# A fused decoder layer: row maxima added by one-hot matmuls, loads over two queues, VectorE normalises

## The chip, the cores and the metric

One Trainium2 chip, all 8 of its cores. Each core takes 8 of the 64 sequences and runs the same program on them; no core talks to another. The time is that of the slowest core, in microseconds (us), for one whole execution. Engines are called as the profile calls them: PE (TensorE matmuls) and PEld (its weight loads), DVE (VectorE), ACT (ScalarE), POOL (GpSimd), SP (SyncE, which here only issues DMAs). Each engine works through its own instructions strictly in the order of the program.

## The reference, cut to what matters

```
x = x + attn(layernorm(x))        # 16 heads of 8, RoPE, ALiBi, causal; 64 x 128 x 128
x = x + xattn(layernorm(x), ctx)  # one head over 120 context rows, two lengths masked
x = x + ffn(layernorm(x))         # router: 4 of 16 experts, plus 2 shared experts

# attn
q = rope(x @ wq.T); k = rope(x @ wk.T); v = x @ wv.T
scores = q k^T / sqrt(8) + slope[h] * (j - i);  causal mask;  softmax;  @ v
out = out @ out_w.T + out_b
# ffn, every expert computed for every token
y[e] = (silu(x @ gate_w[e]) * (x @ up_w[e])) @ down_w[e]
out = sum_e combine[t, e] * y[e] + shared experts
```

## The kernel before, in words

The core's 8 sequences (batches 0 to 7) form four quarters of two batches (for the projections) and two chunks of four (for the experts). The scores of a batch are made in four units of four heads, so there are 32 units, 0 to 31; unit i belongs to batch i // 4.

Everything on an engine runs in an order written out by hand as a table of steps: `TENSOR_ORDER`, `VECTOR_ORDER`, `SCALAR_ORDER`, `POOL_ORDER`. A step is a name and a number: `T.5` is step T of unit 5, `C3.1` step C3 of batch 1. SP's order is plain code. The steps that matter here:

- A0, N1: mean and variance of a quarter of x (DVE; POOL adds epsilon and takes the power -1/2), and its normalised rows (DVE, line 597). A1: transpose on PE. AQ, AK, AV: projections on PE, and RoPE on DVE (lines 627 to 633).
- A3, A4, B3, B4: q and k are split into three bf16 parts each (ACT copies, POOL subtracts for q, DVE for k). SP's `stack(h)` then copies six pairs of parts by DMA into `stacks[h]`, the operand of all score matmuls of quarter h: 64 rows of a causal mask, six groups of 8 rows of parts, and 8 bias rows. The mask rows are filled by ACT and DVE (step FL, four per quarter), the bias rows by a DMA (`bias(h)`).
- S: four score matmuls of 120 rows into the bank pS, whose row maxima DVE takes (line 647) into `mx`. There is one bank, so S of the next unit waits for DVE.
- M: after four S of a batch POOL doubles `mx`, PE transposes it, ACT and DVE split the maxima into `nm` (32 x 128 bf16). MD: ACT issues a DMA that writes `nm` into two rows of the stack, and from then on the same matmul gives the scores less their maximum.
- T: four matmuls into the bank pT with the operands the other way round (scores transposed, maximum taken off); ACT takes the exponential (line 515) into PT. V: PT times the values. U, C1 to C3: normalise by the row sums, output projection, residual x1. VW: the context times its output weights, twice for the whole core.
- N2, C4 to C7: layer norm and cross attention of a batch; N3: the third layer norm. For N2 and N3 POOL does all three operations: epsilon (line 384), power (386), normalise (389).
- L3, R, K: transposes of a chunk, router. E and F: the expert matmuls (E: gate and up in three passes each, F: down), 18 experts for each chunk; DVE, ACT and POOL follow each of them (lines 741 and 747, 555 and 571, 464). W: the gate and up weights are split into two parts (ACT and POOL) before the first E.
- MK: the mask of the cross attention, eight operations on POOL. XB, XW: biases added to the residuals on POOL.

So the span falls into: the start up to the first T; a stretch in which chunk 0 passes through attention and cross attention, with part of chunk 1; and, from L3.0 on, the experts, with the rest of chunk 1 laid in between.

Of the kernel before, what the change touches and what calls it, by code (L numbers as in the profile page):

```python
# [20 lines left out]
BF16 = mybir.dt.bfloat16  # L21
I32 = mybir.dt.int32
ALU = mybir.AluOpType
# [10 lines left out]
QB = 2  # L34
# [30 lines left out]
WARM = 15  # L65
THIRDS = 3

def steps(table):
# [17 lines left out]
    FL.2 A0.0 A0.1 N1.0 FL.3 FL.6 N1.1 AQ.0 AK.0 A3.0 A0.2 A0.3 A4.0 N1.2 AQ.1 N1.3 AK.1 AQ.2 AK.2 FL.7 S.0 A3.1 S.1 FL.8 S.2 A4.1 S.3 A3.2 S.4 M.0  # L86
    S.5 FL.10 S.6 S.7 AK.3 S.8 M.1 S.9 S.10 A4.2 S.11 AQ.3 S.12 C1.0 S.13 A3.3 S.14 M.2 C3.0 S.15 S.16 A4.3 S.17 M.3 C1.1 S.18 C5.0 S.19 C3.1 FL.12
# [99 lines left out]
def decoder(nc, x, ctxT, lens, q_side, k_side, late, rows, gate, up, down, mask_rows, bias_rows, out):  # L187
# [4 lines left out]
    with ctx:  # L192
# [829 lines left out]
```

## Time and profile before

| | |
|---|---|
| median of 2 runs | 209.72 us (208.49 to 210.95) |
| the profiled execution | 208.29 us |
| its span, on core 5, the slowest | 206.2 us |
| spans of the 8 cores | 200.9 to 206.2 us |
| busy on core 5 | PE 168.1 us, DVE 129.2, ACT 122.8, POOL 113.9 |

The profile is of one execution, on its slowest core. The time of an execution is 2.1 us more than the span of that core.

### The profile page before, as it was taken

The numbers are of one execution on the slowest core, as the hardware profiler recorded it, in microseconds if no ns is written. First come the engines' busy times: TensorE is split into PE (matmuls) and PEld (weight loads), VectorE is DVE, ScalarE is ACT, GpSimd is POOL, SyncE is SP. The second block draws the span as 40 slices with busy tenths as digits, with TensorE's granted clock in tenths as the row PEclk, the third lists the DMA queues.
The fourth block names the chain that finished last, engine by engine and source line by source line (L and its number), as shares of the span: only waits on it lengthen the run. The fifth ranks groups of instructions, "written<-read, shape, count | busy, mean of one in ns | idle before, by whom it ended". The sixth has DMA issues, their size and how long they took to land.

```text
span 206.2 us, 3718 instructions; the slowest of 8 cores (200.9 to 206.2 us)
## 1 busy us (share of the span) xinstructions
PE 168.1 (82%) x1239; PEld 131.9 (64%) x1239; DVE 129.2 (63%) x334; ACT 122.8 (60%) x305; POOL 113.9 (55%) x153
## 2 busy tenths in 40 slices
PE   8595748296676959888899998989699699999980
PEld 6364537153464736566578886877588589889870
DVE  1558785359746755578666663865399965756550
ACT  6448765247735756464568686757555158768752
POOL 3514171843475998733236847677933308375664
PEclk9858888859958995899999999999999799999997
DMA  4603657724612520000000000000000100000001
GB/s 106 155 0 92 151 146 167 243 58 116 220 29 59 170 107 3 2 3 3 2 0 5 0 0 3 0 2 0 3 0 2 51 0 3 0 0 2 3 0 51
DMA packets 10594, 10.09 MB, mean 49 GB/s; under 512 B 1904, under 2 KB 9904, under 8 KB 10160
## 3 DMA queue, kind: packets, MB, share of 16 engines
q1 hardware_dynamic: 10304, 9.79, 17.5%
q8 instruction: 10, 0.16, 0.3%
q10 hardware_dynamic: 272, 0.07, 0.1%
q14 instruction: 8, 0.07, 0.1%
HBM read 6.12 MB, written 0.52 MB: 32 GB/s over the span
## 4 chain that ended last, share of the span: by engine, by line
PE 54%; DMA 12%; POOL 11%; DVE 8%; issue 5%; ACT 4%; SPq 3%; POOLq 1%; DVEq 0%; ACTq 0%
PE pY L930 9%; DMA stacks<-nm 6%; PE pT L833 4%; PE pV L930 4%; DMA ctxs<-ctxT_dram 4%; PE pV L847 3%; PE pX L752 3%; POOL rstd L386 3%; PE pH L917 3%; PE pU L917 2%; PE pH L918 2%; PE pH L919 2%; PE pU L919 2%; PE pU L918 2%; DMA xl<-x_dram 2%
## 5 line engine op out<-in xcount | busy, mean ns | idle before, releaser
L464 POOL TENSOR_TENSOR xw<-kr,xw 128x512 f32<-128x512 f32 x18 | 23.1, 1283 | 25.6 <-ACT kr L571 25.1
L647 DVE TENSOR_REDUCE mx<-pS 128x4 f32<-128x512 f32 x32 | 22.0, 687 | 16.2 <-PE pS L812 15.9
L464 POOL TENSOR_TENSOR xw<-qr,xw 128x512 f32<-128x512 f32 x18 | 23.1, 1283 | 11.9 <-ACT qr L571 6.4
L930 PEld LDWEIGHTS pY<-w_d,xn1T 128*128 128x128 f32 x216 | 27.5, 191 | 2.8 <-issue 1.0
L515 ACT ACTIVATE PT<-pT 128x512 f32<-128x512 f32 x32 | 19.1, 597 | 17.1 <-PE pT L833 15.3
L741 DVE SCALAR_TENSOR_TENSOR th<-th,pH 128x512 f32<-128x512 f32 x27 | 18.5, 686 | 16.9 <-ACT th L555 16.8
L930 PE MATMUL pY<-w_d,xn1T 128*128 128x128 f32 x216 | 28.9, 276 | 0.0
L555 ACT ACTIVATE th<-pH 128x512 f32<-128x512 f32 x27 | 16.3, 605 | 9.3 <-PE pH L919 9.2
L812 PE MATMUL pS<-stacks 120*128 120x128 bf16 x128 | 15.1, 251 | 7.1 <-DVE mx L647 6.4
L833 PE MATMUL pT<-stacks 120*128 120x128 bf16 x128 | 14.7, 247 | 6.5 <-DMA stacks<-nm 5.1
L747 DVE SCALAR_TENSOR_TENSOR xn1T<-th,pU 128x512 f32<-128x512 f32 x27 | 18.5, 686 | 1.6 <-PE pY L930 0.7
L571 ACT ACTIVATE qr<-pY,comb 128x128 f32<-128x128 f32 x56 | 16.0, 375 | 4.7 <-PE pY L930 4.7
L384 POOL TENSOR_SCALAR mv<-mv 128x1 f32<-128x1 f32 (+1 forms) x20 | 4.9, 247 | 24.7 <-DVE mv L592 24.7
L812 PEld LDWEIGHTS pS<-stacks 120*128 120x128 bf16 x128 | 10.3, 115 | 11.1 <-DVE mx L647 8.2
L833 PEld LDWEIGHTS pT<-stacks 120*128 120x128 bf16 x128 | 9.6, 110 | 11.1 <-DMA stacks<-nm 5.6
L475 ACT ACTIVATE stacks<-mask_sb 64x2048 bf16<-64x2048 bf16 x8 | 15.1, 1898 | 0.9 <-DMA mask_sb<-mask_rows_dram 0.9
L847 PE MATMUL pV<-PT,Vs 128*9 128x128 f32 x256 | 13.3, 291 | 1.5 <-ACT PT L515 1.3
L386 POOL TENSOR_TENSOR rstd<-mv,mhalf 128x1 f32<-128x1 f32 (+1 forms) x20 | 13.6, 680 | 1.7
L917 PE MATMUL pH<-x3h,gate_l 128*128 128x512 f32 x27 | 12.8, 475 | 0.1
L571 ACT ACTIVATE kr<-pY,comb 128x128 f32<-128x128 f32 x36 | 10.3, 371 | 4.3 <-PE pY L930 4.3
L930 PE MATMUL pV<-w_d,xn1T 128*128 128x128 f32 x72 | 10.6, 295 | 2.5 <-DVE xn1T L747 2.5
L930 PEld LDWEIGHTS pV<-w_d,xn1T 128*128 128x128 f32 x72 | 9.9, 206 | 3.3 <-DVE xn1T L747 2.9
(173 smaller groups left out, 404.6 us busy)
## 6 DMA issues: line engine op xcount, KB each, us to landing
stacks<-split SPq DMA_DIRECT2D x24, 128.0 KB
gate_raw<-gate_dram SPq DMA_DIRECT2D x1, 1152.0 KB, 8.0
up_raw<-up_dram SPq DMA_DIRECT2D x1, 1152.0 KB, 7.8
w_d<-down_dram SPq DMA_DIRECT2D x1, 1152.0 KB, 6.2
xl<-x_dram SPq DMA_DIRECT2D x4, 128.0 KB, 5.0
stacks<-bias_rows_dram SPq DMA_DIRECT2D x4, 128.0 KB
out_dram<-xw SPq DMA_DIRECT2D x2, 256.0 KB, 2.2
ctxs<-ctxT_dram SPq DMA_DIRECT2D x1, 480.0 KB, 7.3
```

The lines of the kernel that those rows point to most:

```text
L386: pool.tensor_tensor(dst, var, mhalf[:, 0:var.shape[1]], ALU.pow).then_inc(signal, 1)
L464: pool.tensor_tensor(so_far, yw[i % 2], so_far, ALU.add).then_inc(s.acc_ok, 1)
L515: act.activation(PT[:, i % 2, :], pT[:, :], ACT.Exp).then_inc(s.p_ok, 1)
L571: last = act.activation(yw[i % 2][:, q, :], bank[:, q * SEQ:(q + 1) * SEQ], ACT.Copy, scale=comb[:, m, q, e:e + 1])
L647: dve.reduce_max(mx[:, b % 2, u * HU:(u + 1) * HU], pS[:, :].rearrange("p (j k) -> p j k", j=HU), AX.X).then_inc(s.mx_ok, 1)
L741: dve.scalar_tensor_tensor(act_a[:, i % 2, :], th[:, i % 2, :], 1.0, H_BANK[SECOND[i]][:, :], ALU.add, ALU.mult).then_inc(s.a_ok, 1)
L747: dve.scalar_tensor_tensor(gb[:, i % 2, :], act_a[:, i % 2, :], 0.5, U_BANK[SECOND[i]][:, :], ALU.mult, ALU.mult).then_inc(s.g_ok, 1)
L812: last = pe.matmul(pS[:, j * SEQ:(j + 1) * SEQ], Qs[b // QB][0:ROWS, h, seq], Ks[b // QB][0:ROWS, h, seq], start=True, stop=True)
L833: last = pe.matmul(pT[:, j * SEQ:(j + 1) * SEQ], Ks[b // QB][0:ROWS, h, seq], Qs[b // QB][0:ROWS, h, seq], start=True, stop=True)
L847: last = pe.matmul(pV[j * TILE:j * TILE + VC, u * SEQ:(u + 1) * SEQ], Vs[:, b // NB, b % NB, u * HU + j, :], PT[:, i % 2, j * SEQ:(j + 1) ...
L917: pe.matmul(bank, lo[:, e, :], x3h[:, m], start=True, stop=False)
L930: last = pe.matmul(Y_BANK[SECOND[i]][:, q * SEQ:(q + 1) * SEQ], gb[:, i % 2, q * SEQ:(q + 1) * SEQ], w_d[:, e, :], start=True, stop=True)
```

## The change

For batches 0 to 3 (chunk 0) the maxima no longer go into the stack by DMA. Instead each of the four matmuls of a T unit is preceded by one that adds them in PSUM: the moving operand is `nm` (32 x 128), the stationary one a column of `of_head`, a 32 x 16 table with a one for each head, broadcast to 128 columns. `of_head` is made once on POOL (step XK). Batches 4 to 7 keep the DMA. As the stack of quarter 0 is no longer written to, quarter 3 uses it again, so there are three stacked operands, 12 fills and 3 bias DMAs, where there were 16 and 4; `stack(3)` waits for the last T of quarter 0.

The loads are in another order: x of quarter 0 first, the columns of the q and k constants that the first matmuls need on ACT's queue, the others on SP's, and lengths, context and the late constants ahead of `stack(0)`. DVE normalises in N2 and N3, and adds epsilon for the first quarter. The kmask operations are steps of their own, one for each batch. All four tables are new; VW.0 and VW.1 now stand ahead of the first S, and the C steps of chunk 1 go mostly in pairs of batches.

```
-            sp.dma_start(mask_sb[:, :, :], mask_rows).then_inc(s.mask_in, 16)
-            sp.dma_start(xl[:, quarter(0), :], x_c[0]).then_inc(s.x_in[0], 16)
-            sp.dma_start(q_sb[:, :], q_side).then_inc(s.q_in, 16)
-            sp.dma_start(xl[:, quarter(1), :], x_c[1]).then_inc(s.x_in[1], 16)
-            sp.dma_start(k_sb[:, :], k_side).then_inc(s.k_in, 16)
+            load(0)
+            sp.dma_start(mask_sb[:, :, :], mask_rows).then_inc(s.mask_in, 16)
+            load(1)
+            sp.dma_start(q_sb[:, FIRST_Q:], q_side[:, FIRST_Q:]).then_inc(s.qb_in, 16)
+            sp.dma_start(k_sb[:, FIRST_K:], k_side[:, FIRST_K:]).then_inc(s.kb_in, 16)
             bias(0)
...
+            act.dma_start(q_sb[:, 0:FIRST_Q], q_side[:, 0:FIRST_Q]).then_inc(s.qa_in, 16)
+            act.dma_start(k_sb[:, 0:FIRST_K], k_side[:, 0:FIRST_K]).then_inc(s.ka_in, 16)
...
+                if h >= BUFFERS:
+                    sp.wait_ge(s.t_ps, (h - BUFFERS + 1) * QUARTER_UNITS)
...
                 if step == "N2":
                     pool.wait_ge(s.var2_ok, i + 1)
                     rstd_of(rstd[:, g:g + 1], mv[:, g, 1:2], s.rstd2_ok)
-                    pool.wait_ge(s.rstd2_ok, i + 1)
-                    normalise(xn2[:, g], x1[:, i, :], mv[:, g], rstd[:, g:g + 1], s.xn2_ok)
...
+                if step == "N2":
+                    dve.wait_ge(s.rstd2_ok, i + 1)
+                    normalise(xn2[:, one], x1[:, i:i + 1], mv[:, one], rstd[:, one], s.xn2_ok)
...
                 if step == "T":
-                    if u == 0:
-                        pe.wait_ge(s.nm_in[b % 2], 16 * (b // 2 + 1))
+                    if u == 0 and b < BY_CHOICE:
+                        pe.wait_ge(s.nm_ok, b + 1)
+                        if b == 0:
+                            pe.wait_ge(s.of_head_ok, 1)
+                    elif u == 0:
+                        pe.wait_ge(s.nm_in[b % 2], 16 * ((b - BY_CHOICE) // 2 + 1))
...
+                        if b < BY_CHOICE:
+
+                            pe.matmul(cols, of_head[:, h:h + 1].broadcast_to([2 * HEADS, SEQ]), nm[:, b % 2, :], start=True, stop=False)
+                        last = pe.matmul(cols, Ks[b // QB][0:ROWS, h, seq], Qs[b // QB][0:ROWS, h, seq], start=b >= BY_CHOICE, stop=True)
```

PE, from the fifth S unit to the first T unit. Names: pS is the bank of S, pT that of T, pX<-late_sb,ctxs is VW, pY and pU<-xn1T are the projections of quarter 3, pX<-q_sb,mx is the transpose of the maxima, pH<-k_sb,xn1T is AV. Before:

```order
L812 MATMUL pS<-stacks 128x128 x4
L825 MATMUL pX<-q_sb,mx 32x128
L812 MATMUL pS<-stacks 128x128 x4
L802 MATMUL pX<-late_sb,ctxs 120x128 x4
L812 MATMUL pS<-stacks 128x128 x4
L785 MATMUL pY<-xn1T,k_sb 128x256
L786 MATMUL pY<-xn1T,k_sb 128x256
L812 MATMUL pS<-stacks 128x128 x4
L785 MATMUL pU<-xn1T,q_sb 128x256
L786 MATMUL pU<-xn1T,q_sb 128x256
L825 MATMUL pX<-q_sb,mx 32x128
L833 MATMUL pT<-stacks 128x128 x4
```

The same place after:

```order
L836 MATMUL pS<-stacks 128x128 x8
L806 MATMUL pU<-xn1T,q_sb 128x256
L807 MATMUL pU<-xn1T,q_sb 128x256
L836 MATMUL pS<-stacks 128x128 x4
L849 MATMUL pX<-q_sb,mx 32x128
L815 MATMUL pH<-k_sb,xn1T 128x128 x2
L836 MATMUL pS<-stacks 128x128 x4
L864 MATMUL pT<-nm,of_head 128x128
L865 MATMUL pT<-stacks 128x128
L864 MATMUL pT<-nm,of_head 128x128
L865 MATMUL pT<-stacks 128x128
```

The first T unit stood behind eight S units and the second transpose of maxima; now it stands behind six S units and the first transpose, each of its four matmuls has another ahead of it, VW is gone from this place, and the projections of quarter 3 have moved up.

SP, the DMAs from the start to the first copies of parts (stacks<-split). Before:

```order
L343 DMA mask_sb<-mask_rows_dram 64x256
L344 DMA xl<-x_dram 128x2x128
L345 DMA q_sb<-q_side_dram 128x640
L346 DMA xl<-x_dram 128x2x128
L347 DMA k_sb<-k_side_dram 128x640
L333 DMA stacks<-bias_rows_dram 8x8192
L350 DMA xl<-x_dram 128x2x128 x2
L341 DMA stacks<-split 8x16x512
L341 DMA stacks<-split 8x32x256 x5
```

After:

```order
L352 DMA xl<-x_dram 128x2x128
L355 DMA mask_sb<-mask_rows_dram 64x256
L352 DMA xl<-x_dram 128x2x128
L357 DMA q_sb<-q_side_dram 128x256
L358 DMA k_sb<-k_side_dram 128x384
L339 DMA stacks<-bias_rows_dram 8x8192
L352 DMA xl<-x_dram 128x2x128 x2
L362 DMA len_i<-lens_dram 128x8
L363 DMA ctxs<-ctxT_dram 128x8x120
L364 DMA late_sb<-late_dram 128x410
L349 DMA stacks<-split 8x16x512
```

The lengths, the context and the late constants stood behind the copies of quarter 0 and now stand ahead of them; 384 columns of the q constants and 256 of the k constants have gone to ACT's queue.

DVE, in the first chunk's experts (th and xn1T are the two operations of an expert, x<-pX,xl with its two statistics is C3, sm,smax is C5). Before:

```order
L741 SCALAR_TENSOR_TENSOR th<-th,pH 128x512
L747 SCALAR_TENSOR_TENSOR xn1T<-th,pU 128x512
L676 ISA sm,smax<-pX,kmask 128x120
L676 ISA smax 128x1
L741 SCALAR_TENSOR_TENSOR th<-th,pH 128x512
L747 SCALAR_TENSOR_TENSOR xn1T<-th,pU 128x512
L665 TENSOR_TENSOR x<-pX,xl 128x128
L589 BN_STATS stats<-x 128x6
L592 BN_AGGR mv<-stats 128x2
```

After:

```order
L681 TENSOR_TENSOR x<-pX,xl 128x128
L597 BN_STATS stats<-x 128x6
L600 BN_AGGR mv<-stats 128x2
L762 SCALAR_TENSOR_TENSOR th<-th,pH 128x512
L768 SCALAR_TENSOR_TENSOR xn1T<-th,pU 128x512
L608 TENSOR_SCALAR xn<-x,mv,rstd 128x128 x2
L762 SCALAR_TENSOR_TENSOR th<-th,pH 128x512
L768 SCALAR_TENSOR_TENSOR xn1T<-th,pU 128x512
```

The two normalisations of a pair of batches (line 608) now stand on DVE between two experts, behind statistics that went by one expert earlier, and wait there for POOL's power.

## Rows read from the trace of the kernel before

**Rows 1.** The page's first line and its list of busy times.

```profile
span 206.2 us, 3718 instructions; the slowest of 8 cores (200.9 to 206.2 us)
PE 168.1 (82%) x1239; PEld 131.9 (64%) x1239; DVE 129.2 (63%) x334; ACT 122.8 (60%) x305; POOL 113.9 (55%) x153
```

**Rows 2.** By stretch: us, busy PE, PEld, DVE, ACT, POOL, PEclk, DMA share, GB/s.

```profile
0.00:24.50 24.50, 17.66 (x53) 13.26 (x53) 13.99 (x46) 15.76 (x17) 8.42 (x20) 0.79 0.43 101
24.50:41.40 16.90, 8.84 (x60) 6.44 (x60) 10.52 (x21) 7.89 (x14) 8.75 (x14) 0.84 0.64 179
41.40:87.50 46.10, 36.57 (x394) 24.71 (x394) 29.58 (x75) 26.00 (x61) 31.59 (x50) 0.80 0.29 85
87.50:198.30 110.80, 102.79 (x717) 85.67 (x718) 73.76 (x192) 70.27 (x205) 61.32 (x68) 0.98 0.01 4
```

**Rows 3.** The chain that ended last, in order of time: start, us, what.

```profile
22.65 7.34 DMA ctxs<-ctxT_dram
30.04 2.06 PE pX L802 x8
33.52 7.86 DMA stacks<-nm
53.17 4.68 DMA stacks<-nm
84.97 0.33 PE pT L833 x4
```

**Rows 4.** Timeline, the start: start, us, engine, line, what, idle before.

```profile
7.33 0.48 DVE L589 BATCH_NORM_STATS2 stats<-xl 128x6 f32<-128x128 f32 x2 [1.60 <-DMA xl<-x_dram]
8.02 0.57 DVE L597 TENSOR_SCALAR xn<-xl,mv,rstd 128x128 f32<-128x128 f32 x2
24.52 0.40 PE L812 MATMUL pS<-stacks 120*128 120x128 bf16 x4 [0.70 <-DMA stacks<-split]
25.85 0.68 DVE L647 TENSOR_REDUCE mx<-pS 128x4 f32<-128x512 f32 x1
```

**Rows 5.** First normalisation to first row maximum: us, DVE busy, PEclk, DMA share, GB/s.

```profile
8.02:25.85 17.83, 13.23 (x41) 0.71 0.34 78
```

**Rows 6.** Timeline, around the first T unit.

```profile
33.17 0.33 DVE L654 SCALAR_TENSOR_TENSOR nm<-high,late_sb,pX 32x128 bf16<-32x128 bf16 x1
41.43 0.61 PE L833 MATMUL pT<-stacks 120*128 120x128 bf16 x4 [4.02 <-DMA stacks<-nm]
```

**Rows 7.** PE's waits from 41.43 to 87.5: us, times, longest.

```profile
PE pT L833 <- DMA stacks<-nm: 5.1, 2, 4.0
PE pS L812 <- DVE mx L647: 2.8, 4, 1.4
PE pX L752 <- POOL xn L389: 2.4, 3, 1.3
```

**Rows 8.** Groups, normalisations and an expert's addition: busy, mean ns, idle before.

```profile
L389 POOL TENSOR_SCALAR xn<-x,mv,rstd 128x128 f32<-128x128 f32 x8 | 6.5, 806 | 0.8
L597 DVE TENSOR_SCALAR xn<-xl,mv,rstd 128x128 f32<-128x128 f32 x8 | 2.7, 380 | 0.8 <-POOL rstd L386 0.8
L464 POOL TENSOR_TENSOR xw<-kr,xw 128x512 f32<-128x512 f32 x18 | 23.1, 1283 | 25.6 <-ACT kr L571 25.1
```

**Rows 9.** PE's waits from 87.5 to 198.3.

```profile
PE pV L930 <- DVE xn1T L747: 1.9, 1, 1.9
PE pX L752 <- POOL x L389: 1.7, 1, 1.7
PE pX L752 <- POOL xn L389: 1.2, 2, 0.6
```

**Rows 10.** Timeline, a DVE operation beside a long POOL one, and its like without.

```profile
47.84 1.82 POOL L436 TENSOR_TENSOR gate_l<-gate_raw,gate_h 128x768 fp32r<-128x768 f32 x1 [0.24 <-ACT gate_h L469]
48.03 1.90 DVE L633 TENSOR_TENSOR qr<-qr,rope_b 128x256 f32<-128x256 f32 x1
14.48 0.42 DVE L633 TENSOR_TENSOR kr<-kr,rope_b 128x256 f32<-128x256 f32 x1
```

More of the change, by code:

```diff
@@ L65 @@
 WARM = 15
+BUFFERS = 3
+BY_CHOICE = 4
+FIRST_Q, FIRST_K = 384, 256
 THIRDS = 3
@@ L109 @@
+    F.19 F.20 F.21 F.22 F.23 F.24 F.25 F.26 F.27 F.28 F.29 F.30 F.31 F.32 F.33 F.34 F.35
 """)
@@ L127, in __init__ @@
         self.x_in = [sem(f"x_in{c}") for c in range(QUARTERS)]
-        self.q_in, self.k_in, self.rows_in, self.late_in = (sem(f"{n}_in") for n in ("q", "k", "rows", "late"))
+        self.qa_in, self.qb_in, self.ka_in, self.kb_in = (sem(f"{n}_in") for n in ("qa", "qb", "ka", "kb"))
+        self.rows_in, self.late_in = sem("rows_in"), sem("late_in")
         self.c_in, self.gate_in, self.up_in, self.down_in = sem("c_in"), sem("gate_in"), sem("up_in"), sem("down_in")
@@ L291, in decoder @@
         block = ctx.enter_context(nc.Block())
-        STACKED = 16 * (1 + len(PAIRS))
+        STACKED = [16 * (len(PAIRS) + int(h < BUFFERS)) for h in range(QUARTERS)]
         def group_rows(g):
@@ new lines, in _ @@
+            load(2)
+            load(3)
+            sp.dma_start(len_i[:, :], lens.unsqueeze(0).broadcast_to([128, BATCH])).then_inc(s.c_in, 16)
+            sp.dma_start(ctxs[:, :, :], ctxT.rearrange("b d k -> d b k")).then_inc(s.c_in, 16)
+            sp.dma_start(late_sb[:, :], late).then_inc(s.late_in, 16)
+            stack(0)
+            bias(1)
+            sp.dma_start(rows_sb[:, :], rows.unsqueeze(0).broadcast_to([128, rows.shape[0]])).then_inc(s.rows_in, 16)
+            stack(1)
+            bias(2)
@@ L367, in _ @@
+            sp.dma_start(gate_raw[:, :, :], gate).then_inc(s.gate_in, 16)
+            stack(2)
+            sp.dma_start(up_raw[:, :, :], up).then_inc(s.up_in, 16)
+            stack(3)
+            sp.dma_start(w_d[:, :, :], down).then_inc(s.down_in, 16)
             for m in range(CHUNKS):
@@ L379, in _, with rstd_of @@
             sums = [0]
[L381 to L385 removed]
+            def rstd_of(dst, var, signal, added=False):
+                if not added:
+                    sums[0] += 1
+                    pool.tensor_scalar(var, var, EPS, None, ALU.add).then_inc(s.eps_ok, 1)
+                    pool.wait_ge(s.eps_ok, sums[0])
                 pool.tensor_tensor(dst, var, mhalf[:, 0:var.shape[1]], ALU.pow).then_inc(signal, 1)
[L388 to L389 removed]
             for step, i in POOL_ORDER:
@@ L592, in moments @@
                     last = dve.bn_aggr(mean_var[:, q, :], st[:, q, :])
+                if add:
+                    link(last)
+                    last = dve.tensor_scalar(mean_var[:, :, 1], mean_var[:, :, 1], EPS, None, ALU.add)
                 last.then_inc(signal, 1)
@@ L612, in _ @@
                         dve.wait_ge(s.xn1_ok, h - 1)
-                    moments(xl[:, quarter(h)], stats1[:, g], mv1[:, g], s.var1_ok)
+                    moments(xl[:, quarter(h)], stats1[:, g], mv1[:, g], s.var1_ok, add=h == 0)
                 if step == "N1":
```

139 lines of the change are left out of this document (64 added, 75 removed).

## The prediction

> **What bounds the kernel now.** I read the page's busy times first: PE is busy for 168.1 of 206.2 us, far more than any other engine [rows 1], so the questions are where its 38 us of idleness lie and how much of the rest is work that must be done anyway. The busy times by stretch answer that [rows 2]. I cut the span at three places: 24.5 (the first S unit), 41.4 (the first T unit) and 87.5 (L3.0, the transposes ahead of the experts). From 87.5 to 198.3 PE is busy for 102.79 of 110.80 us at a granted clock of 0.98: this is a fixed mass of work, and it ends where it ends only because it begins at 87.5. Ahead of that PE is idle for 6.8 us in the first stretch, 8.1 in the second, 9.5 in the third, and its clock is only 0.79 to 0.84 of full. So the end of the kernel is, nearly one for one, the time of L3.0 plus what PE has left, and the change must be judged by when L3.0 starts and by what the experts' stretch gains or loses.
>
> The chain of work that ended last [rows 3] names what holds L3.0 back: the context's load of 7.34 us, VW behind it with 2.06 us at a slow clock, then the DMA of the maxima, 7.86 us from its issue to the first T unit, and once more 4.68 us for a later batch. The timeline shows the first of them in place [rows 6]: `nm` is ready at 33.50 (33.17 + 0.33), the first T unit starts at 41.43, and PE has nothing to do for 4.02 us of it. This DMA is 8 KB; it is slow because it shares the rings with other traffic: the stretch 24.5 to 41.4 moves 179 GB/s with the DMA engines 64% busy, the highest of the four [rows 2].
>
> **Part 1, the start up to the first T.** The first S unit starts on PE at 24.52, but its row maximum only at 25.85 [rows 4], since DVE is not yet through with its own list. Between its first normalisation at 8.02 and that maximum DVE is busy for 13.23 of 17.83 us [rows 5]. So DVE's list ahead of S.0 sets the time, and it can shrink at most by its 4.6 us of idleness. The change adds to this list a fill and a subtraction of k (about 0.65 and 0.42 us) and the addition of epsilon, and takes nothing away. What it gives is an earlier start: the second quarter's x is there at 7.33 [rows 4], and both statistics stand ahead of the first normalisation. It moves up by one place on SP, and the constants that stood ahead of it are now on another queue, beside it. I take 1.0 us earlier for S.0's maximum, with bounds of 0 (the bytes ahead of x are the same as before, and the DVE list is longer by 1.1) and 3 (the idle time mostly gone, since the copies of parts need not wait for AV and the steps are in a better order).
>
> On the two queues the Trainium skill (DMA: Bandwidth & Descriptors, "Issuing engines are not separate DMA queues") says that DMAs from different engines run on the same 16 DMA engines and interleave, and that only the issue time is saved. By that rule I would expect the low half of this term, about 0.5 us, and a forecast later by 0.5 us; no row of the kernel before has two queues loading at once at the start.
>
> From S.0's maximum to `nm` takes 33.50 - 25.85 = 7.65 us before [rows 4, 6]. In it VW.0's 2.06 us stand on PE [rows 3]; they go, and the projections AK.3 and AQ.3 of quarter 3 come instead, four matmuls of 256 columns of about the same weight. I leave 7.65. VW itself now stands ahead of S.0, where PE is idle for 6.8 us [rows 2], so I cost it at nothing; if the context's load (7.34 us from its issue [rows 3]) were late there, VW would hold S.0. It is issued some 15 us earlier than before, so this has room. Then T.0 needs no DMA. AV.2 and S.5 stand between M.0 and T.0, and S.5 needs the maximum of S.4, some 0.6 us behind `nm`. So T.0 starts at 33.5 - 1.0 + 0.6 = 33.1 instead of 41.43: **8.3 us earlier**, bounds 6 and 10.5.
>
> **Part 2, from T.0 to L3.0**, 46.10 us before, of which PE is busy 36.57 [rows 2].
> Added: 16 T units get four more matmuls each. A T unit of four takes 0.33 us of PE's time at the full clock (at 84.97 in [rows 3]) and 0.61 us at the slow clock [rows 6]. No row shows a stationary operand broadcast from one column over 32 rows; I take it as a matmul like the ones beside it, since it streams the same 128 columns, and at the mixed clock 0.42 for four: 16 x 0.42 = +6.7 us. Bounds: half of that (3.4), if the weight load hides better, and 16 x 0.61 = 9.8 us. Also two S units and one T unit more stand in this stretch, and one AV less: +0.7.
> Removed: the second wait for the maxima, 5.1 - 4.0 = 1.1 us, and the waits for POOL's normalise, 2.4 us [rows 7]. POOL is busy for 31.59 of these 46.10 us [rows 2]; it loses eight normalises of 0.806 us [rows 8] and most of the kmask operations, while DVE gains eight of about 0.34 (0.380 with disturbed ones [rows 8]), 3 us on an engine busy 64%. Of the 2.8 us for which PE waits for row maxima [rows 7] I take off half, since the added matmuls fill just those gaps. Together -4.9.
> The clock: 0.80 granted means that PE spent about 40% of the stretch at 1.2 GHz instead of 2.4. The stall of 4 us before the first T precedes the slow units (0.61 us each) at its start. With the stalls gone I take 0.85 in place of 0.80 on the 44 us of work that there are now: 44 x (1 - 0.80/0.85) = -2.6. Bounds: 0, and -6 at a clock of 0.93.
> Sum: +6.7 + 0.7 - 4.9 - 2.6 = **-0.1**, I write 0, with bounds of -6 and +5.
> Three buffers: `stack(3)` waits for T.7. Its last copies need the parts of quarter 3, which come from steps behind T.11, so the wait is never the last. Nobody queues behind it on SP but the down weights, needed only by F.0. The six copies lie well ahead of S.24, as before. ACT loses two fills and four DMA issues; it was 56% busy here, so that is worth nothing by itself.
>
> **Part 3, the experts.** The PE work behind L3.0 is the same. PE is idle for 8.0 us of 110.8 [rows 2], 2.9 of them waiting for POOL's normalise [rows 9]. On DVE the operation takes 0.46 us less, but it stands in line between experts. I take **-1.0 us**, bounds -3 and +3. The stall of 1.9 us on DVE [rows 9], where it works through the router of chunk 1, remains: the new order puts K0 and K1 together.
>
> **The sum.** 208.3 (the profiled execution: 206.2 and 2.1 around it) - 8.3 + 0 - 1.0 = 199.0. Since the three terms are each taken near their middle and the new orders can create a wait that no row shows, I add 0.5: **199.5 us**. The profiled execution is 0.7% under the median of the two runs (209.72), so against that the gain is 4.9%, against its own time 4.2%.
>
> **Rivals.**
> A. PE takes the gain back. The one-hot matmuls lie inside the loop T, exponential, T, which has one bank, so all of their time counts; the clock stays at 0.80. Then part 2 is +6.7 + 0.7 - 1.1 (only the DMA wait goes) - 1.2 = +5.1, and the time 204.6 us. For it: PE was busy 79% of this stretch, and adding 18% to its work makes it nearly full. Against it: the waits in the third stretch [rows 7] are such that other work fills them.
> B. Better than forecast: the denser stretch gets the full clock (-5 in part 2) and the experts' stretch gets back most of the 2.9 us (-1 more): 193.5 us. For it: from 87.5 on, where PE is hardly ever idle, the clock is 0.98. Against: the 36.6 us at 0.80 include many short waits of the S and T loops that remain.
> C. Slower: DVE's normalise is held by POOL. One row shows such a thing: an addition on DVE that takes 0.42 us takes 1.90 when it runs beside POOL's split of the weights of 1.82 us, and ends just after it [rows 10]. The change puts 16 normalises on DVE, beside POOL's splits and its additions of 1.28 us for each expert [rows 8]. At 1.5 us a hit and eight hits on PE's path this is +12 us, 211.5 us. It decides from the point where about six hits lie on the path, which is where the gain of 8.8 is used up. Against it: the first normalisations on DVE, some of them beside POOL, have a mean of 0.380 us [rows 8], so a typical hit is far smaller, and DVE has slack in the experts (busy 73.76 of 110.80 [rows 2]).
> The Trainium skill (GPSIMD Engine Reference, "1. Specifications", the entry SBUF interfaces) says that GpSimd shares its SBUF interfaces with VectorE and contends with instructions that use two of the ports or have two SBUF inputs. By that rule the trace agrees for the addition above, which has two SBUF inputs.
> D. The first T is early, but the next quarter's stack or the gate weights are not there. The last copy of quarter 1 depends on DVE and POOL steps that still stand behind S.0. This is a stall of 1 to 3 us somewhere, and I hold it inside the forecast's range.
>
> **How the numbers follow.** Forecast with its own range of 196.5 to 203: 0.54. A: 0.22. B: 0.16. C: 0.08. The range for all but 2 in 10 reaches from 194.5 to 206. About 2% is what a measurement of this kernel can tell from no change; against 209.7 that is 205.5, and against the profiled 208.3 it is 204.1, so A is split: most of it within 2%. Faster by over 2%: 0.54 + 0.16 + 0.05 = 0.75. Within: 0.17. Slower by over 2%: C in full, 0.08.
>
> **What would show it.** In the profile of the changed kernel: the first row of T at 31 to 35 us (part 1), with no DMA of `nm` ahead of it; the busy time of PE between T.0 and L3.0 about 6 us up at the old clock, or less at a better one, and that stretch 44 to 48 us long (part 2); L3.0 at 78 to 81 us; 117 to 120 us from there to the end (part 3). DVE's normalise at a mean under 0.45 us speaks against C, one over 0.8 for it. I am wrong if a T unit with its one-hot matmuls costs over 1 us of PE at the full clock, if S.0 is not earlier than 25 us because of the longer DVE list or a late context, or if PE waits for DVE between experts.

## The result and the profile after

The changed kernel took 221.54 us (median of 11 runs, 219.97 to 223.01), the kernel before 208.37 us (median of 10, 206.8 to 210.95). The ratio is 1.064, with a 95% interval of 1.060 to 1.068: **slower by 6.4%**, where 199.5 us was forecast, and outside the range. The profiled execution took 224.41 us, 2.0% above the fastest, and counts as slow, while all ratios here are of fast executions, in which no die is held at a lower clock than the other. It serves for the account below all the same, since its eight cores show one picture: each has a granted clock of 0.50 to 0.54 from 34 to 76 us.

The page of the changed kernel, its first line, busy times, the two lines of PE and its clock in 40 slices of the span, and the two groups of T:

```profile
span 222.2 us, 3851 instructions; the slowest of 8 cores (214.6 to 222.2 us)
PE 198.9 (89%) x1303; PEld 144.9 (65%) x1303; DVE 136.5 (61%) x349; ACT 118.8 (53%) x303; POOL 101.4 (46%) x137
...
PE   8678589999999999898897999999999699999980
PEclk9979655555555555557999999999999979999996
...
L865 PE MATMUL pT<-stacks 120*128 120x128 bf16 x128 | 25.3, 262 | 0.0
L864 PE MATMUL pT<-nm,of_head 32*128 32x128 bf16 x64 | 18.1, 283 | 0.3 <-ACT PT L523 0.3
```

Against [rows 1] PE has 64 instructions more, the one-hot matmuls, and is busy for 30.8 us more. The two digit lines belong together: from the sixth slice to the eighteenth PE is busy for eight or nine tenths and more, and all that time it has half its clock.

By stretch, with the columns of [rows 2]: from shortly before `nm` to the first T, from there to L3.0, and from L3.0 into the last steps:

```profile
26.35:35.68 9.33, 7.76 (x39) 5.92 (x37) 5.29 (x10) 5.75 (x9) 3.63 (x6) 0.50 0.57 140
35.68:106.48 70.80, 67.16 (x467) 37.69 (x466) 34.84 (x86) 27.35 (x63) 26.18 (x42) 0.53 0.21 66
106.48:213.00 106.52, 102.08 (x712) 84.48 (x713) 78.00 (x201) 68.75 (x202) 53.01 (x60) 0.98 0.01 4
```

The middle stretch was 46.10 us long with PE busy for 36.57 at a clock of 0.80 [rows 2]. It is 70.80 now, and PE is idle for only 3.6 us of it. So no wait was added: PE itself became slow. Behind it the clock is 0.98, as before.

| | before | after | forecast |
|---|---|---|---|
| first row maximum | 25.85 | 27.02 | 24.9 |
| first T | 41.43 | 35.68 | 33.1 |
| first T to L3.0 | 46.1 | 70.8 | 46.1 |
| L3.0 to the end of the span | 118.7 | 115.7 | 117.7 |
| span | 206.2 | 222.2 | 196.9 |

The forecast is without its margin of 0.5 us.

Of the 16.0 us by which the span grew, the first T gave -5.8, the stretch behind it +24.7, the experts -3.0.

The timeline of PE, the first T units in place (start, us, what, idle before). First the slowest core, second T unit:

```profile
38.18 0.28 PE L864 MATMUL pT<-nm,of_head 32*128 32x128 bf16 x1 [0.26 <-ACT PT L523]
38.39 0.29 PE L865 MATMUL pT<-stacks 120*128 120x128 bf16 x1
38.61 0.28 PE L864 MATMUL pT<-nm,of_head 32*128 32x128 bf16 x1
38.83 0.29 PE L865 MATMUL pT<-stacks 120*128 120x128 bf16 x1
...
39.69 0.29 PE L865 MATMUL pT<-stacks 120*128 120x128 bf16 x1
39.77 0.63 PE L836 MATMUL pS<-stacks 120*128 120x128 bf16 x4
```

Matmuls are pipelined, so one reads the distance of their starts, not their durations: 0.21 to 0.22 us between two matmuls of different heights. From the last of the unit to the next S matmul, both of 120 rows, it is only 0.08. The unit of eight takes 1.59 us, from 38.18 to 39.77. Four alone took 0.40 before at the same low clock, from 41.43 [rows 6] to the next S:

```profile
41.83 0.63 PE L812 MATMUL pS<-stacks 120*128 120x128 bf16 x4
```

The eight matmuls were forecast at twice the four; they take four times as long.

On core 7 of the same execution the first T unit ran at the full clock (timeline, then busy times by stretch):

```profile
32.31 0.23 PE L864 MATMUL pT<-nm,of_head 32*128 32x128 bf16 x1
32.47 0.23 PE L865 MATMUL pT<-stacks 120*128 120x128 bf16 x1
32.63 0.23 PE L864 MATMUL pT<-nm,of_head 32*128 32x128 bf16 x1
32.79 0.23 PE L865 MATMUL pT<-stacks 120*128 120x128 bf16 x1
32.86 0.39 PE L836 MATMUL pS<-stacks 120*128 120x128 bf16 x4
```

```profile
31.67:34.00 2.33, 1.86 (x16) 1.12 (x14) 1.49 (x3) 0.61 (x2) 0.09 (x1) 1.00 0.89 229
34.00:86.00 52.00, 51.73 (x354) 27.30 (x354) 21.77 (x54) 20.65 (x45) 17.45 (x27) 0.51 0.28 86
```

Here the distance is 0.16 us: this T unit, which began at 31.67, costs 1.19 us even at 2.4 GHz. And the clock, which was full when the T units began, fell to 1.2 GHz within two of them and stayed there for 52 us, in which PE was never idle for more than 0.3 us altogether.

The Trainium skill (TensorE: Matmul & The Clock Gate, "What's actually happening") says that the clock is set by how busy PE has been of late. The trace differs: busy for 51.73 of 52.00 us, granted 0.51. The measurement decides, and what it is in the work that keeps the clock down had to be found by runs.

### The profile page after: what moved, and what is told of

Read it like the earlier page. It is cut to its first block, busy times and chain, and to the rows that moved or that the text cites. A ratio compares the mean times of both kernels' runs of the same rounds, so it can differ in the third digit from the quotient of the medians.

```text
span 222.2 us, 3851 instructions; the slowest of 8 cores (214.6 to 222.2 us)
## 1 busy us (share of the span) xinstructions
PE 198.9 (89%) x1303; PEld 144.9 (65%) x1303; DVE 136.5 (61%) x349; ACT 118.8 (53%) x303; POOL 101.4 (46%) x137
## 4 chain that ended last, share of the span: by engine, by line
PE 64%; DVE 16%; POOL 6%; issue 5%; ACT 4%; DMA 2%; POOLq 1%; SPq 0%; DVEq 0%; ACTq 0%
PE pT L865 8%; PE pY L962 7%; PE pT L864 6%; PE pV L879 6%; PE pS L836 5%; PE pX L773 5%; PE pV L962 3%; DVE th L762 3%; DVE xn1T L768 3%; DMA xl<-x_dram 2%; PE pH L949 2%; PE pH L951 2%; PE pH L950 2%; POOL kmask L435 2%; PE pU L951 2%
## 5 line engine op out<-in xcount | busy, mean ns | idle before, releaser
L470 POOL TENSOR_TENSOR xw<-kr,xw 128x512 f32<-128x512 f32 x18 | 23.2, 1287 | 16.5 <-ACT kr L579 15.5
L865 PE MATMUL pT<-stacks 120*128 120x128 bf16 x128 | 25.3, 262 | 0.0
L836 PE MATMUL pS<-stacks 120*128 120x128 bf16 x128 | 19.1, 300 | 1.7 <-DVE mx L660 1.6
L864 PE MATMUL pT<-nm,of_head 32*128 32x128 bf16 x64 | 18.1, 283 | 0.3 <-ACT PT L523 0.3
L879 PE MATMUL pV<-PT,Vs 128*9 128x128 f32 x256 | 16.2, 347 | 2.0 <-DVE nm L670 1.3
L865 PEld LDWEIGHTS pT<-stacks 120*128 120x128 bf16 x128 | 11.5, 105 | 9.0 <-issue 1.1
L836 PEld LDWEIGHTS pS<-stacks 120*128 120x128 bf16 x128 | 13.3, 136 | 5.9 <-DVE mx L660 2.9
L397 POOL TENSOR_TENSOR rstd<-mv,mhalf 128x1 f32<-128x1 f32 (+1 forms) x20 | 12.5, 623 | 5.0 <-DVE mv L603 3.5
L441 POOL COPY mx<-mx 128x16 f32<-128x16 f32 x8 | 2.1, 257 | 25.5 <-DVE mx L660 25.5
L864 PEld LDWEIGHTS pT<-nm,of_head 32*128 32x128 bf16 x64 | 6.3, 98 | 10.2 <-issue 3.3
```

The lines of the kernel that those rows point to most:

```text
L470: pool.tensor_tensor(so_far, yw[i % 2], so_far, ALU.add).then_inc(s.acc_ok, 1)
L836: last = pe.matmul(pS[:, j * SEQ:(j + 1) * SEQ], Qs[b // QB][0:ROWS, h, seq], Ks[b // QB][0:ROWS, h, seq], start=True, stop=True)
L864: pe.matmul(cols, of_head[:, h:h + 1].broadcast_to([2 * HEADS, SEQ]), nm[:, b % 2, :], start=True, stop=False)
L865: last = pe.matmul(cols, Ks[b // QB][0:ROWS, h, seq], Qs[b // QB][0:ROWS, h, seq], start=b >= BY_CHOICE, stop=True)
L879: last = pe.matmul(pV[j * TILE:j * TILE + VC, u * SEQ:(u + 1) * SEQ], Vs[:, b // NB, b % NB, u * HU + j, :], PT[:, i % 2, j * SEQ:(j + 1) ...
```

## The experiments

Two things are in the stretch that were not there before: matmuls of 32 rows, and the change between operands of 32 and of 120 rows from one matmul to the next. The suspects also include the broadcast operand and the sum of two matmuls in one bank. Each comparison is with runs of the kernel before on the same chip.

**The added matmuls taken out.**

```
-                        if b < BY_CHOICE:
-                            pe.matmul(cols, of_head[:, h:h + 1].broadcast_to([2 * HEADS, SEQ]), nm[:, b % 2, :], start=True, stop=False)
-                        last = pe.matmul(cols, ..., start=b >= BY_CHOICE, stop=True)
+                        last = pe.matmul(cols, ..., start=True, stop=True)
```

> The changed kernel without its 64 one-hot matmuls; everything else, orders, loads and buffers, is kept, so the maxima of batches 0 to 3 are not taken off. In the changed kernel a T unit of batches 0 to 3 is eight matmuls that start 0.217 us apart (1.74 us), where four in a row take 0.43 at the same clock, and the granted clock is 0.50 from 26 us to the end of batch 3. Theory 1 (the one-hot matmuls cost both the time and the clock): the T units fall back to 0.43 or 0.22 us, the clock recovers, the stretch from the first T to the transposes ahead of the experts shrinks from 70.8 us to 42 to 48, and the time is 193 to 199 us. Theory 2 (the new order of S and T units, without the idle waits, keeps the clock down by itself): the clock stays near 0.5 in that stretch, which takes 50 to 55 us, and the time is 201 to 206 us. Theory 3 (DVE normalising or the three buffers are the loss): still over 212 us.

Measured: 195.33 us (195.17 to 195.49), 0.938 of before (0.932 to 0.943), as the first theory had it. The whole loss, and more, sits in 64 matmuls: 26 us for what 64 matmuls at 0.055 to 0.107 us would do in 3.5 to 7. The rest of the change gains 12.7 us against the kernel before; the forecast gave it 15.5, its gain of 8.8 and the 6.7 that it charged for these matmuls.

**The same sums with operands of 120 rows.** `nm` and `of_head` get 120 rows, those from 32 on zero.

```
-        nm = sb("nm", [2 * HEADS, 2, SEQ], BF16)
-        of_head = sb("of_head", [2 * HEADS, HEADS], BF16)
+        nm_all = sb("nm", [ROWS, 2, SEQ], BF16)
+        nm = nm_all[0:2 * HEADS]
+        of_head = sb("of_head", [ROWS, HEADS], BF16)
...
+                    pool.memset(nm_all[:, :, :], 0.0).then_inc(s.of_head_ok, 1)
...
-                            pe.matmul(cols, of_head[:, h:h + 1].broadcast_to([2 * HEADS, SEQ]), nm[:, b % 2, :], start=True, stop=False)
+                            pe.matmul(cols, of_head[:, h:h + 1].broadcast_to([ROWS, SEQ]), nm_all[:, b % 2, :], start=True, stop=False)
```

> The one-hot matmuls with operands of 120 rows in place of 32, rows 32 to 119 zero, so that they have the height of the score matmuls they alternate with; same sums. If the alternation of heights (32 rows, 120 rows) is what exposes each weight load, matmuls start 0.108 us apart at the low clock, a T unit takes 0.87 us, and the time falls to 202 to 209 us. If it is the broadcast operand or the accumulation in pairs, the spacing stays at 0.217 and the time at 220 to 223 us.

Measured: 194.8 us (194.03 to 195.56), 0.935 of before (0.925 to 0.945); once more on another chip 194.88 us, 0.937 (0.932 to 0.943), where 194 to 196.5 was expected. With the same number of matmuls, the same columns, the same broadcast and the same sums in PSUM, all 26.7 us are gone. Its page line, its windows (first T to L3.0, L3.0 on) and a T unit in its timeline:

```profile
PEclk9976975999999958999999999999999799999996
```

```profile
33.89:78.37 44.48, 36.34 (x468) 25.59 (x465) 37.34 (x87) 26.84 (x64) 26.42 (x43) 0.92 0.35 107
78.37:185.80 107.43, 103.05 (x718) 85.35 (x719) 78.23 (x202) 69.60 (x205) 53.94 (x61) 0.98 0.01 4
```

```profile
33.89 0.23 PE L868 MATMUL pT<-nm,of_head 120*128 120x128 bf16 x1
33.96 0.22 PE L869 MATMUL pT<-stacks 120*128 120x128 bf16 x1
34.01 0.22 PE L868 MATMUL pT<-nm,of_head 120*128 120x128 bf16 x1
34.07 0.22 PE L869 MATMUL pT<-stacks 120*128 120x128 bf16 x1
```

The starts lie 0.055 us apart, a third of the 0.16 on core 7 above at the same clock, and the clock is 0.92 over the stretch. So the spacing is that of the first theory, and the time is lower than either theory had it, since the clock came back too, which neither held. Padded, the 64 matmuls cost less than these executions, two of each kernel, can tell (194.8 beside 195.33 without them).

The Trainium skill (TensorE: Matmul & The Clock Gate, "Wait — 56ns, not 53.3ns?") gives 106.7 ns between starts at 1.2 GHz and 55.6 ns at 2.4 GHz for 128 columns. The padded unit agrees with it (0.055 us); the alternating ones, at 0.217 and 0.16 us, do not.

**The heights not alternated.** The four one-hot matmuls of 32 rows first, then the four of the scores, each a sum of its own. The maxima of batches 0 to 3 are so not taken off.

```
+                    for j in range(HU if b < BY_CHOICE else 0):
+                        h = u * HU + j
+                        cols = pT[:, j * SEQ:(j + 1) * SEQ]
+                        pe.matmul(cols, of_head[:, h:h + 1].broadcast_to([2 * HEADS, SEQ]), nm[:, b % 2, :], start=True, stop=True)
...
+                        last = pe.matmul(cols, ..., start=True, stop=True)
```

> In each T unit of batches 0 to 3 the four one-hot matmuls come first and the four score matmuls after them, at 32 and 120 rows as before; each starts and stops its own sum, so the maxima are not taken off. If each change of height exposes a weight load, only two of eight loads are exposed and a unit takes about 1.1 us at the low clock (time 205 to 211 us). If the broadcast operand is slow to load, the four one-hots stay 0.217 apart and the scores go to 0.108: 1.3 us a unit, 210 to 214 us. If accumulation in pairs was the cause, all eight go to 0.108 and a unit takes 0.87 us.

Measured: 205.49 us (204.25 to 206.72), before 208.07. Its timeline on the slowest core, and the stretch 34 to 76 us on that core (3) and then on core 1:

```profile
34.22 0.60 PE L862 MATMUL pT<-nm,of_head 32*128 32x128 bf16 x4 [0.26 <-ACT PT L523]
34.75 0.61 PE L866 MATMUL pT<-stacks 120*128 120x128 bf16 x4
35.15 0.63 PE L836 MATMUL pS<-stacks 120*128 120x128 bf16 x4
```

```profile
34.00:76.00 42.00, 41.30 (x350) 25.70 (x351) 21.97 (x53) 20.27 (x44) 17.20 (x26) 0.51 0.34 100
```

```profile
34.00:76.00 42.00, 35.65 (x433) 23.77 (x433) 34.96 (x83) 25.88 (x61) 25.87 (x41) 0.92 0.42 110
```

A unit of eight takes 0.93 us at the low clock instead of 1.59, so the time is lost at the change of height, not on the short operand as such. The expected 1.1 us held two exposed loads. One shows: the four short ones and the change behind them take 0.53 us, the four scores 0.40. But the kernel is still 10 us slower than without these matmuls. The two windows say why: one program, one execution, and core 1 passes at a clock of 0.92 while core 3 stays at 0.51. Core 1's span is 190.2 us, core 3's 204.5; four of the cores kept 0.92, the others had 0.84, 0.80, 0.65 and 0.51. So two effects are there, and the second one is the clock.

**The operand written out.** A table of 32 x 16 x 128 instead of the broadcast column.

```
+                    pool.tensor_copy(wide[:, :, :], of_head[:, :].unsqueeze(2).broadcast_to([2 * HEADS, HEADS, SEQ])).then_inc(s.of_head_ok, 1)
...
-                            pe.matmul(cols, of_head[:, h:h + 1].broadcast_to([2 * HEADS, SEQ]), nm[:, b % 2, :], start=True, stop=False)
+                            pe.matmul(cols, wide[:, h, :], nm[:, b % 2, :], start=True, stop=False)
```

> The one-hot operand written out once as a table of 32 x 16 x 128 on POOL, so that the stationary operand is read with a step of one and not as one column broadcast; still 32 rows, still alternating. If the broadcast is the cause, the spacing falls to 0.108 us and the time to 202 to 209 us; if heights or pairs are, spacing 0.217 and 220 to 225 us (POOL's copy of 2048 elements may delay the first T by 1 to 2 us).

Measured: 223.68 us (222.93 to 224.43), and the starts still lie 0.21 to 0.22 us apart. The broadcast, which the prediction named as the thing that no row showed, has no part in it.

**64 and 96 rows.** The edit is that of the padded kernel with 64 and 96 in place of ROWS.

> As the padded kernel, but the one-hot operands have 64 rows (rows 32 to 63 zero) and the score matmuls 120. If any difference in the number of 32-row groups that a matmul uses (2 against 4) exposes the next weight load, the spacing is 0.217 us at the low clock and the time 218 to 223 us. If only a single row group is treated so, it is as with 120 rows: 194 to 196 us.

> The same with 96 rows (3 groups against 4). If the number of row groups decides: 218 to 223 us. If heights over 64 count as the full array: 194 to 196 us. A cost that grows with the number of empty rows would give a time between those of 64 and 120 rows.

Measured: 64 rows 221.27 us (221.04 to 222.11), 96 rows 196.81 us (196.48 to 197.13), 0.939 of before (0.934 to 0.945). A T unit with 64 rows at the low clock, then one with 96 rows at the full clock:

```profile
37.17 0.28 PE L868 MATMUL pT<-nm,of_head 64*128 64x128 bf16 x1 [0.26 <-ACT PT L525]
37.38 0.29 PE L869 MATMUL pT<-stacks 120*128 120x128 bf16 x1
37.61 0.29 PE L868 MATMUL pT<-nm,of_head 64*128 64x128 bf16 x1
```

```profile
40.95 0.22 PE L868 MATMUL pT<-nm,of_head 96*128 96x128 bf16 x1
41.01 0.22 PE L869 MATMUL pT<-stacks 120*128 120x128 bf16 x1
41.07 0.22 PE L868 MATMUL pT<-nm,of_head 96*128 96x128 bf16 x1
```

There is a step between 64 and 96: 64 rows beside 120 behave as 32 do, 96 beside 120 as 120 do. The loss does not grow with the rows that are left out.

**32 rows for two batches, 120 for the next two.**

```
+                            rows = 2 * HEADS if b < 2 else ROWS
+                            pe.matmul(cols, of_head[0:rows, h:h + 1].broadcast_to([rows, SEQ]), nm_all[0:rows, b % 2, :], start=True, stop=False)
```

> One-hot operands of 32 rows for batches 0 and 1, of 120 rows for 2 and 3. If the low clock follows from the alternation while it lasts, the clock is 0.5 up to the last T unit of batch 1, returns soon behind it and stays; a T unit costs 1.74 us before and 0.44 (0.055 apart) behind, and the time is midway: 206 to 210 us. If the clock, once down, stays down for reasons of its own in this stretch, units of batches 2 and 3 take 0.87 us and the time is over 212 us.

Measured: 207.08 us (206.43 to 207.73), 0.988 of before (0.980 to 0.997), near the middle between 196 and 221. Two stretches of one core, ahead of the first padded T and behind it:

```profile
48.00:60.00 12.00, 12.00 (x93) 6.29 (x92) 5.74 (x14) 4.54 (x9) 3.52 (x6) 0.50 0.11 43
60.00:73.70 13.70, 12.58 (x163) 9.76 (x161) 10.45 (x25) 10.48 (x26) 8.34 (x13) 0.88 0.20 50
```

PE had no idle time at all in the first of them, at 0.50; with the change to 120 rows its clock came back in the same stretch. The low clock begins ahead of the first T on most cores (0.50 from 26.35 us in the changed kernel), and for a while in the padded kernel too (the 7 and 5 in the sixth and seventh slice of its line above); there it recovers at the first T, and here it lasts about as long as the matmuls of 32 rows do. It is not the start that keeps it down.

**No change of height, but few rows everywhere.** In batches 0 to 3 both matmuls of a pair have 32 rows. The first 32 rows of the stack are mask rows, so the scores themselves are left out.

```
+                        rows = 2 * HEADS if b < BY_CHOICE else ROWS
+                        last = pe.matmul(cols, Ks[b // QB][0:rows, h, seq], Qs[b // QB][0:rows, h, seq], start=b >= BY_CHOICE, stop=True)
```

> In the T units of batches 0 to 3 the one-hot matmuls have 32 rows and the score matmuls also only their first 32 (most of the scores is left out there), so that all eight of a unit have one height and none alternates. If the low clock comes from few rows in the array, the clock falls as in the changed kernel, though units are short: spacing 0.108, 0.87 us a unit, time 203 to 210 us. If it comes from the exposed weight loads, between which nothing streams, the spacing is 0.055 and the clock that of the padded kernel: 194 to 198 us.

Measured: 210.01 us (208.04 to 210.14), 1.009 of before (1.004 to 1.013). Its first T to L3.0, and part of a T unit:

```profile
33.50:93.76 60.26, 56.73 (x467) 37.38 (x466) 35.04 (x86) 27.48 (x63) 26.18 (x42) 0.54 0.24 76
```

```profile
41.80 0.31 PE L870 MATMUL pT<-stacks 32*128 32x128 bf16 x1
41.91 0.31 PE L868 MATMUL pT<-nm,of_head 32*128 32x128 bf16 x1
42.02 0.31 PE L870 MATMUL pT<-stacks 32*128 32x128 bf16 x1
```

Starts 0.11 us apart: the load is hidden again. The clock is 0.54 all the same, so it stays low with matmuls of few rows even where their height does not change. On cores 2 and 6 it was 1.00 from 24 to 33 us, ahead of the first T, and 0.54 and 0.58 from 34 to 86. It is not so on every core: in seven executions four of the 56 cores kept a mean clock of 0.92 to 0.94 over their whole span, which was 193.0 to 197.0 us. In the changed kernel no core of fourteen executions had a mean above 0.86. The values in the operands differ as well in this run; whether they have a part in the clock was not tested.

**All maxima by DMA again,** the rest as changed.

```
-BY_CHOICE = 4
+BY_CHOICE = 0
```

and four steps MD, each one step behind its M, in ACT's table.

> The changed kernel with the maxima of all batches by DMA again, issued by ACT one step behind the maxima, as in the kernel before; everything else as changed. (Quarter 3 uses quarter 0's stack again, in which its old maxima then stand while its row maxima are taken.) If the removal of the DMA from the path is what the padded kernel gains: the first T comes 4 to 8 us later than in it, later DMAs cost 2 to 4 more, and the time is 199 to 205 us. If the gain comes from the loads, the orders and DVE's normalise instead: 195 to 198 us.

Measured: 205.51 us (204.58 to 206.44), 0.981 of before (0.969 to 0.992). Its first T unit, and PE's longest wait:

```profile
40.36 0.61 PE L865 MATMUL pT<-stacks 120*128 120x128 bf16 x4 [6.54 <-DMA stacks<-nm]
```

```profile
PE pT L865 <- DMA stacks<-nm: 8.4, 3, 6.5
```

That is 0.5 us over the range of the first theory, and 7.5 over that of the second. The kernel with 96 rows ran on the same chip at 196.81 us, the kernel before at 209.65: removing the DMA from the path is worth 8.7 us, everything else in the change 4.1 (1.7 to 6.5 by the interval of the ratio, with two executions). The 8.7 us hold more than the later start of T, 40.36 us beside 35.33: from 34 to 76 us the eight cores have a granted clock of 0.71 to 0.84 here, and of 0.88 to 0.96 with 96 rows.

**POOL normalises again,** on top of the padded operands.

```
+                    pool.tensor_scalar(xn2[:, g], x1[:, i, :], mv[:, g, 0:1], rstd[:, g:g + 1], ALU.subtract, ALU.mult).then_inc(s.xn2_ok, 1)
```

The same for N3, and DVE's two calls go.

> The padded kernel (120 rows) with the normalisations of N2 and N3 back on POOL, at POOL's own N2 and N3 steps. If DVE's faster normalise is a gain as forecast: 1 to 3 us over the padded kernel, 196 to 198 us. If POOL holds it up on DVE as the rival had it: 1 us or more under it, 191 to 194 us.

Measured: 195.47 us (194.44 to 196.47 in three executions, a fourth took 202.13), 0.941 (0.935 to 0.948); the padded kernel on the same chip 194.88 us, 0.937 (0.932 to 0.943). The intervals overlap: no difference that this measurement can tell. They leave room for some 2 us either way, so the 1 us of either theory is neither shown nor excluded.

**One queue for the first loads,** on top of the padded operands.

```
+            sp.dma_start(q_sb[:, 0:FIRST_Q], q_side[:, 0:FIRST_Q]).then_inc(s.qa_in, 16)
             sp.dma_start(mask_sb[:, :, :], mask_rows).then_inc(s.mask_in, 16)
             load(1)
+            sp.dma_start(k_sb[:, 0:FIRST_K], k_side[:, 0:FIRST_K]).then_inc(s.ka_in, 16)
...
-            act.dma_start(q_sb[:, 0:FIRST_Q], q_side[:, 0:FIRST_Q]).then_inc(s.qa_in, 16)
-            act.dma_start(k_sb[:, 0:FIRST_K], k_side[:, 0:FIRST_K]).then_inc(s.ka_in, 16)
```

> The padded kernel with the first loads of the q and k constants on SP's queue, behind the mask and behind the second quarter of x, in place of ACT's. If two queues only save issue time: 0 to 1 us over the padded kernel. If the second queue brings the data itself earlier: 1 to 3 us over it, with x of quarter 1 and the first projection as much later.

Measured: 195.01 us (192.76 to 195.36), 0.936 (0.928 to 0.944), beside 194.88 with two queues. That is within 1 us, as the theory without a gain had it, and the intervals leave room for some 2 us either way. DVE's statistics show when x lands. With one queue those of quarter 0 start at 2.80 to 2.98 us on the eight cores, with two at 4.22 to 4.49 (the second run of the padded kernel); those of quarter 1 start at 6.32 and 6.37 in the median. So the second queue makes the first load later by 1.4 us and brings x of quarter 1 no earlier.

## Why the prediction was wrong

**The step that failed** is the first term of part 2. The stationary operand was taken "as a matmul like the ones beside it, since it streams the same 128 columns", +6.7 us with bounds of 3.4 and 9.8. It streams the same columns, but it has 32 rows beside 120, and at each change between the two heights the next matmul starts late: the runs fit a weight load that is not hidden there. The four additional matmuls and the delay of the four beside them cost 1.19 - 0.22 = 0.97 us a unit at the full clock (core 7; four at 0.055 apart take 0.22), 1.59 - 0.40 = 1.19 at the low one, where 0.42 was taken. All 16 units together take 25.75 us on the slowest core, each counted to the start of PE's next matmul. At 0.40 a unit of four they would take 6.4: the term is +19.3 us, where +6.7 stood. The prediction named "a T unit with its one-hot matmuls costs over 1 us of PE at the full clock" as what would make it wrong; that came, with 1.19 us. But it looked for the unknown in the broadcast, which costs nothing, and its upper bound was the price of a like matmul at the low clock, so it did not hold the case at all.

**The clock term** had the wrong sign. -2.6 us was taken for a clock of 0.85, by the reasoning that stalls precede slow units; bounds 0 and -6. It was 0.53 with hardly a stall. In the padded kernel, with rows like those of before, the clock did rise to 0.92, about what the bound of -6 stood for (0.93). Rival B rested on the same reasoning ("where PE is hardly ever idle, the clock is 0.98").

What the two cost can be counted against the padded kernel. Its stretch from the first T to L3.0 is 44.48 us with 36.34 busy, that of the changed kernel 70.80 with 67.16. Eight matmuls of one height at the low clock are 8 x 0.108 = 0.86 us, 16 units of them 13.8, so of the 30.8 us more of PE work 25.75 - 13.8 = 12.0 are the changing heights. The other 18.8 are put down to the clock, 0.53 instead of 0.92. 4.5 us of idleness went, since a slower PE is waited for and does not wait: 12.0 + 18.8 - 4.5 = 26.3. The run with 32 rows in both matmuls measures the split in another way: it takes the alternation away and leaves the clock. Its 16 units take 15.4 us, 0.96 each, since one change of height is left behind each of them; that is 10.4 less, and the stretch gets shorter by 70.80 - 60.26 = 10.5 us. So 12 us are the changes of height, and some 14 the clock. In whole times it is 221.5, 210.0 without the alternation and 194.9 with the clock too.

**Part 1** was right in its mechanism: no DMA stands ahead of the first T any more. In the padded kernel T starts at 33.89 against 33.1 forecast, and 8.24 us after the first row maximum, where 8.25 was taken. In the changed kernel it starts at 35.68: the maximum is later, at 27.02, and from there it takes 8.66 us with PE's clock at 0.50. Over the eight cores the median of the first T is 33.59, before 40.56. The smaller step in it, S.0 earlier by 1.0 us, failed: the maximum stands at 27.02 and in the padded kernel at 25.65, where 24.9 was forecast. On the slowest core x of the second quarter came no sooner:

```profile
7.34 0.49 DVE L597 BATCH_NORM_STATS2 stats<-xl 128x6 f32<-128x128 f32 x2 [1.95 <-DMA xl<-x_dram]
```

(the changed kernel; 7.33 before [rows 4]). That core is not like the others: over the eight the median of this start is 6.60, before 7.38, so x did come 0.8 us sooner, as forecast. The median of the first maximum is 25.04 all the same, before 24.47. What took it is the list on DVE. On the slowest core DVE is busy for 15.40 of the 18.99 us from its first normalisation to the maximum, 2.2 more than in [rows 5], and in the median of the eight cores for 15.35 beside 13.32 us, where the prediction had the list longer by 1.1.

**On the two queues** no gain in time shows, 195.01 us with one and 194.88 with two; 0.5 us is less than these executions can tell. The first load lands 1.4 us later when the second queue loads beside it. The Trainium skill (DMA: Bandwidth & Descriptors, "Issuing engines are not separate DMA queues") says that such DMAs interleave on the same engines, and the trace agrees.

**The waits in part 2** went about as forecast, as far as a clean clock shows them. The padded kernel has the stretch at 44.5 us (forecast 44 to 48), 36.34 us busy at 0.92. The DMA's waits are gone, and where 2.4 us of waiting for POOL's normalise stood [rows 7], 1.8 for DVE's stand. The kernel that goes back to DMA waits 8.4 us for it. No wait of PE for another DMA is in the padded stretch, so rival D did not come. That the DMA of the maxima is slow because of the other traffic, as the prediction says, was not tested.

**Part 3** was forecast at -1.0 us with bounds of ±3; it is -3.0, at the bound, and -3.6 padded, outside it. PE is idle there for 4.4 of 107.43 us, before for 8.0 of 110.80 [rows 2]. It is not the new place of the normalise, since the kernel with POOL's has the same 115 us from L3.0 to the end. Which piece of the new orders it is was not taken apart.

**Rival A**, PE takes the gain back, was right in kind and held at 0.22, but its price was worked out from the same 0.42 us at an unchanged clock, +5.1 us where +24.7 came. A slower kernel had a chance of 0.08, all of it for rival C. **Rival C**, DVE held by POOL, is seen and is cheap. The timeline of the changed kernel just ahead of L3.0, and two groups of DVE's normalises:

```profile
104.14 2.29 DVE L608 TENSOR_SCALAR x<-xw,mv,rstd 128x128 f32<-128x128 f32 x2
...
104.54 1.80 POOL L446 TENSOR_TENSOR up_l<-up_raw,up_h 128x768 fp32r<-128x768 f32 x1
```

```profile
L608 DVE TENSOR_SCALAR xn<-x,mv,rstd 128x128 f32<-128x128 f32 x8 | 5.8, 743 | 0.0
L608 DVE TENSOR_SCALAR x<-xw,mv,rstd 128x128 f32<-128x128 f32 x8 | 4.7, 596 | 0.1
```

Two operations, of which others of the same group take 0.31 and 0.34 us, take 2.29 together, and end within 0.1 us of POOL's. The means are 0.743 and 0.596 us, between the two signs of 0.45 and 0.8 that I had set; in the padded kernel that of the first group is 0.960, above the sign for C. Yet with POOL's normalise the time cannot be told apart, so C's price of 12 us, made of eight hits on PE's path, was wrong: in the padded stretch PE waits for these operations for 1.8 us in all. The sign was badly chosen, since a mean on DVE does not say who waits.

So a right account of the removed wait, whose removal is worth 8.7 us, came to a wrong total, since what was put in its place was priced at the rate of its neighbours, and the clock was expected to rise where it fell.

## What to carry to other kernels

An added matmul costs what its neighbours cost only if it fits them: in a dense row of matmuls of 120 contraction rows, try 96 rows or more, with zeros if need be, and check in the trace how far the starts lie apart. Where PE is busy all the time with half its clock granted, as here, look at the shape of the work and not for a wait. When the trace of before has no row of the new shape, the upper bound is not the price of the nearest row: the range has to hold a load that is not hidden and the slower of the two clock levels for the whole stretch. The padded version is faster than both kernels: 0.935 of before, and 194.8 us beside 221.5.

## What the runs showed of the hardware that was not expected

- Matmuls of 128 columns with 32 or 64 rows between others of 120 rows start 0.217 us apart at 1.2 GHz and, with 32 rows, 0.16 us apart at 2.4 GHz. With 96 or 120 rows it is 0.055 to 0.06 us at 2.4 GHz, and with 32 beside 32 some 0.11 at 1.2 GHz.
- The granted clock fell from 1.00 to 0.51 while PE was busy for 51.73 of 52.00 us (core 7 of the changed kernel). In the run with short operands for two batches it was 0.50 with them and 0.88 behind them. With short matmuls in groups it depends on the core: 0.92 on four and 0.51 on one, in one execution. With 32 rows in both matmuls it was low on 52 of 56 cores. What decides it there stays open.
- 64 matmuls of 120 rows, added in places where PE waits, cost less than the measurement can tell (194.8 and 195.33 us).
- With one queue the first load of x had landed by 2.80 to 2.98 us, with loads on a second queue beside it by 4.22 to 4.49.
